# A two-layer graph network: the edges of layer 0 in rounds of 32 tiles, softmax weights read from PSUM

**Profile.** One profiled execution on the slowest core, in us unless ns is written; L12 is line 12 of the kernel. 1 busy time (PEld: TensorE's weight loads), 2 busy tenths in 40 slices (PEclk: granted clock), 3 DMA queues, 4 the chain that ended last, 5 costly groups with the idle time before them and its releaser, 6 DMA issues. The chain is left out here.

```text
span 7109.6 us, 86226 instructions
## 1 busy us (share of the span) xinstructions
PE 4880.7 (69%) x21453; PEld 3481.0 (49%) x21454; DVE 3987.2 (56%) x9527; ACT 2618.7 (37%) x5014; POOL 3196.5 (45%) x3260
## 2 busy tenths in 40 slices
PE   4368375777777778368887733355555556999999
PEld 3246134555555578345555523344444444666565
DVE  4248136988888877311121297466666666445443
ACT  0134003555555533033333331355555553222222
POOL 2641605776677758366666500366666661000000
PEclk8568697888898965588888956677677777999999
DMA  1001147887888877243233315455555552000000
GB/s 50 1 0 32 46 162 230 246 243 234 241 244 246 243 191 178 58 108 90 73 81 82 86 58 177 151 149 148 148 146 147 148 148 84 11 10 10 10 10 11
DMA packets 604088, 840.43 MB, mean 118 GB/s; under 512 B 209556, under 2 KB 406907, under 8 KB 603453
## 3 DMA queue, kind: packets, MB, share of 16 engines
q0 software_dynamic: 159136, 383.90, 20.8%
q1 hardware_dynamic: 306877, 405.04, 17.9%
q10 hardware_dynamic: 137972, 50.36, 3.0%
HBM read 687.43 MB, written 158.32 MB: 119 GB/s over the span
## 5 line engine op out<-in xcount | busy, mean ns | idle before, releaser
L1373 POOL DMA_INDIRECT b_got<-tmp_l_table,b_src x928 | 996.1, 1073 | 450.2 <-issue 261.2
L2477 POOL DMA_INDIRECT w_got<-tmp_l_table,w_src x928 | 882.0, 950 | 516.8 <-issue 255.1
L2726 PE MATMUL w_pa<-w_got,w_hot 128*128 128x264 f32 x1856 | 678.8, 527 | 231.7 <-DVE w_got L2633 138.8
L3208 POOL DMA_INDIRECT t_got<-tmp_f_table,t_src x672 | 635.7, 946 | 406.5 <-DVE t_sums L3286 200.6
L1619 PE MATMUL b_pk<-b_keys,b_hot_t 128*128 x1856 | 555.6, 451 | 284.7 <-issue 178.2
L2726 PEld LDWEIGHTS w_pa<-w_got,w_hot 128*128 128x128 f32 x1856 | 460.6, 261 | 357.2 <-issue 253.6
L1619 PEld LDWEIGHTS b_pk<-b_keys,b_hot_t 128*128 128x128 f32 x1856 | 391.8, 222 | 374.3 <-issue 314.0
L3659 DVE SCALAR_TENSOR_TENSOR l_accs<-l_po,l_prob,l_accs 128x256 f32 (+1 forms) x392 | 173.5, 480 | 564.9 <-PE l_po L3768 564.9
L3330 PE MATMUL t_po<-t_w,t_hid 128*128 128x256 f32 x1568 | 413.9, 413 | 109.4 <-issue 89.4
L1634 PE MATMUL b_pa<-b_got,b_hot 128*128 128x260 f32 x1856 | 483.3, 407 | 4.5 <-ACT b_hot L1401 1.8
L3711 ACT ACTIVATE l_h<-l_ph,l_bn 128x896 f32<-128x896 f32 x224 | 245.1, 1097 | 653.6 <-PE l_ph L3758 653.6
(11 more groups left out here) (578 smaller groups left out, 9738.5 us busy)
## 6 DMA issues: line engine op xcount, KB each, us to landing
tmp_g_acc<-b_acc SPq DMA_DIRECT2D x232, 260.0 KB
w_spread<-tmp_g_rel_rows SPq DMA_DIRECT2D x232, 256.0 KB
t_spread<-tmp_f_rel_rows SPq DMA_DIRECT2D x174, 256.0 KB
b_spread<-tmp_g_rel_rows SPq DMA_DIRECT2D x116, 256.0 KB
e_attr<-in_edge_attr ACTq DMA_DIRECT2D x103, 256.0 KB
tmp_f_experts<-t_y SPq DMA_DIRECT2D x28, 896.0 KB
yl_y<-tmp_f_experts SPq DMA_DIRECT2D x20, 896.0 KB, 11.1
b_got<-tmp_l_table,b_src POOLq DMA_INDIRECT x928
```

The costliest lines, as they stand in the source:

```text
L1373: pool.indirect_dma_start(out=got[:, m % NB, u, :], out_offset=None, in_=T["l0_table"], in_offset=bass.IndirectOffsetOnAxis(ap=src[:, m * ...
L2477: pool.indirect_dma_start(out=got[:, p % 3, u, :], out_offset=None, in_=T["l1_table"], in_offset=bass.IndirectOffsetOnAxis(ap=src[:, p * R ...
L2726: mm = pe.matmul(pa[:, (k * RS + n) % SUMS, 0:WV], hot[:, (k * B4 + b) % 3, u - b * U, :], got[:, k, u, 0:WV], start=(u == 2 * n), stop=(u ...
L3208: pool.indirect_dma_start(out=got[:, g % RING, u, :], out_offset=None, in_=T["f_table"], in_offset=bass.IndirectOffsetOnAxis(ap=src[:, g * ...
```

**Timings so far.**

| | before |
|---|---|
| time, median of 3 runs (range) | 7118.74 us (7117.14 to 7124.67) |
| the profiled execution: its own time, span of its trace | 7111.48 us, 7109.6 us |
| busy share of the whole span | TensorE 69%, VectorE 56%, GpSimd 45%, ScalarE 37% |
| first and last matmul of this stage's sums | 1152.0 us, 2544.4 us |
| tiles and rounds in the stage | 928, 58 |

**Task.**

```python
        e = jnp.einsum('ehd,ehd->eh', q[src], k[dst]) * scale      # 4 heads of 64
        m = jax.ops.segment_max(e, dst, num_segments=n)
        ex = jnp.exp(e - m[dst])
        denom = jax.ops.segment_sum(ex, dst, num_segments=n)
        sa = ex / denom[dst]
        agg = jax.ops.segment_sum(sa[:, :, None] * v[src], dst, num_segments=n)
```

**Patch.** A round takes 32 tiles in place of 16, so there are 29 rounds and the transposed scores fill all 128 lanes. The masks are loaded to all lanes, and the memsets of the unused lanes go. The weights get a PSUM bank of their own (`pw`), from which VectorE reads them; `weight`, its copy on ScalarE and its semaphore go. The ring of sums has two banks in place of three, the ring `hot` keeps four buffers. VectorE now weighs the first six batches of round p in round p itself, after its maximum, and the last two at the start of the next round; the orders of the other engines follow. The gathers and their ring of 12 batches stay as they are.

```diff
--- before.py
+++ after.py
     L, H, C = GRAPH, 4, 64
+    R = 32
+    ROUNDS, RS = L.steps // R, R // 2
...
     HB = 3
+    HOTS = 4
     LOOP = 3
-    TIMES = 18
+    TIMES = 9
+    LATER = 6
     SCALE = C ** -0.5
     BATCHES = ROUNDS * B4
     AS = 4
     FIRST = 2 * RS + 3
-    assert LOOP * B4 % NB == 0 and LOOP * B4 % HB == 0 and ROUNDS == 2 + LOOP * TIMES + 2
...
+        spread = s.sb("spread", [P, 2, 2, U * P], BF16)
         hot_t = s.sb("hot_t", [P, HB, U * P])
         apart = s.sb("apart", [P, 2, U, P], BF16)
-        hot = s.sb("hot", [P, B4, U, P])
+        hot = s.sb("hot", [P, HOTS, U, P])
...
-        weight = s.sb("weight", [P, H + RH])
...
         px = s.ps("px", [P, 512])
-        pa = s.ps("pa", [P, 3, 512])
-        p_one, p_chain, p_tops = px[:, 0:P], px[0:H, P:P + 2 * R], px[:, 2 * P:2 * P + 2 * R]
-        p_fade, p_weight = px[:, 2 * P + 2 * R:2 * P + 2 * R + H], px[:, 2 * P + 2 * R + H:3 * P + 2 * R + H]
+        pw = s.ps("pw", [P, 512])
+        pa = s.ps("pa", [P, 2, 512])
+        p_one, p_chain, p_tops = px[:, 0:P], px[0:H, P:P + 2 * R], px[:, P + 2 * R:P + 4 * R]
+        p_fade, p_weight = pw[:, 0:H], pw[:, H:H + RH]
...
         def load_masks(dma, p):
-            dma.dma_start(early[0:RH, :], mask_rows(p, 0, EARLY)).then_inc(early_in, 16)
-            dma.dma_start(late[0:RH, :], mask_rows(p, EARLY, MASK)).then_inc(late_in, 16)
-            dma.dma_start(of[:, 1:1 + 2 * R], T[L.name + "_links"][bass.ds(p, 1), :].rearrange("a n -> (a n)").partition_broadcast(H)
+            dma.dma_start(early[:, :], mask_rows(p, 0, EARLY)).then_inc(early_in, 16)
+            dma.dma_start(late[:, :], mask_rows(p, EARLY, MASK)).then_inc(late_in, 16)
+            dma.dma_start(of[:, 1:1 + 2 * R], T[L.name + "_links"].rearrange("a n -> (a n)")[bass.ds(p * 2 * R, 2 * R)].partition_broadcast(H)
                           ).then_inc(links_in, 16)
...
             def spread_rows(p, h):
 
-                half = 2 * p + h
+                half = B4 // 2 * p + h
                 if not isinstance(half, int) or half >= 2:
                     sp.wait_ge(rows_apart, 2 * (half - 2) + 2)
-                sp.dma_start(spread[:, h, :, :], rel_flat[bass.ds(half * (R // 2 * P), R // 2 * P)].rearrange("(b e) -> b e", b=B4 // 2)
-                             .partition_broadcast(P)).then_inc(spread_in[h], 16)
+                sp.dma_start(spread[:, h % 2, :, :], rel_flat[bass.ds(half * (2 * U * P), 2 * U * P)].rearrange("(b e) -> b e", b=2)
+                             .partition_broadcast(P)).then_inc(spread_in[h % 2], 16)
...
-            def round_(p, two_ahead, behind, two_behind):
+            def round_(p, two_ahead, ahead, now_, behind):
+                if ahead:
+                    spread_rows(p + 1, 2)
+                if behind:
+                    for q in range(LATER - 1, RS // 2):
+                        store(p - 1, q)
+                if ahead:
+                    spread_rows(p + 1, 3)
+                if now_:
+                    store(p, 0)
                 if two_ahead:
                     spread_rows(p + 2, 0)
-                if two_behind:
-                    store(p - 2, RS // 2 - 1)
+                if now_:
+                    store(p, 1)
                 if two_ahead:
                     spread_rows(p + 2, 1)
-                if behind:
-                    for q in range(RS // 2 - 1):
-                        store(p - 1, q)
-
-            for h in range(2):
-                spread_rows(1, h)
-            round_(0, True, False, False)
-            round_(1, True, True, False)
-            with sp.Fori(2, ROUNDS - 2) as p:
-                round_(p, True, True, True)
-            for p in range(ROUNDS - 2, ROUNDS):
-                round_(p, False, True, True)
-            round_(ROUNDS, False, True, True)
-            round_(ROUNDS + 1, False, False, True)
+                if now_:
+                    for q in range(2, LATER - 1):
+                        store(p, q)
...
-                act.wait_ge(spread_in[b // 2], 16 * (p + 1))
+                act.wait_ge(spread_in[b // 2 % 2], 16 * (B4 // 4 * p + b // 4 + 1))
...
-                if not isinstance(p, int) or p:
-                    act.wait_ge(summed, 2 * (m - B4) + 2)
-                act.activation(hot[:, b, :, :], apart[:, b % 2, :, :], ACT.Relu, scale=-1.0, bias=K["ones"][:, 0:1]).then_inc(hot_ready, 1)
+                if not isinstance(m, int) or m >= HOTS:
+                    act.wait_ge(summed, 2 * (m - HOTS) + 2)
+                act.activation(hot[:, b % HOTS, :, :], apart[:, b % 2, :, :], ACT.Relu, scale=-1.0, bias=K["ones"][:, 0:1]).then_inc(hot_ready, 1)
...
             def round_(p, at, two_ahead, ahead, now_, behind):
-                if ahead:
-                    make_hot_t(p + 1, at + 1, 3)
+                def hot_t_of(b):
+                    if ahead:
+                        make_hot_t(p + 1, at + 1, b)
+
+                def hot_of(b):
+                    if now_:
+                        make_hot(p, b)
+                        if b + 1 < B4:
+                            make_apart(p, b + 1)
+
                 if behind:
-                    make_hot(p - 1, 1)
-                    make_apart(p - 1, 2)
-                if two_ahead:
-                    make_hot_t(p + 2, at + 2, 0)
-                if behind:
-                    make_hot(p - 1, 2)
-                    make_apart(p - 1, 3)
-                if two_ahead:
-                    make_hot_t(p + 2, at + 2, 1)
+                    make_hot(p - 1, B4 - 1)
+                if now_:
+                    make_apart(p, 0)
+                hot_t_of(1)
+                hot_t_of(2)
                 if now_:
                     act.wait_ge(drop_ready, p + 1)
                     act.activation(fade[:, :], drop[:, :], ACT.Exp, scale=SCALE).then_inc(fade_ready, 1)
-                if behind:
-                    make_hot(p - 1, 3)
+                hot_of(0)
                 if now_:
-                    make_apart(p, 0)
                     act.wait_ge(diff_ready, p + 1)
                     act.activation(exps[:, :], now[:, :], ACT.Exp, scale=SCALE).then_inc(exp_ready, 1)
-                    make_hot(p, 0)
-                    act.wait_ge(weights_out, p + 1)
-                    act.activation(weight[:, :], px[:, 2 * P + 2 * R:2 * P + 2 * R + H + RH], ACT.Copy).then_inc(weights_ready, 1)
-                if ahead:
+                if ahead and now_:
                     load_masks(act, p + 1)
+                hot_of(1)
+                hot_t_of(3)
+                hot_of(2)
+                hot_t_of(4)
+                hot_of(3)
+                hot_t_of(5)
+                hot_of(4)
+                hot_t_of(6)
+                hot_t_of(7)
+                hot_of(5)
                 if two_ahead:
-                    make_hot_t(p + 2, at + 2, 2)
-                if now_:
-                    make_apart(p, 1)
+                    make_hot_t(p + 2, at + 2, 0)
+                hot_of(6)
...
-            dve.memset(one[:, :, RH:P], 0.0)
-            dve.memset(early[:, :], 0.0)
-            dve.memset(late[:, :], 0.0)
...
                 dve.scalar_tensor_tensor(faded_acc[:, :].rearrange("p (h v) -> p h v", v=V),
-                                         weight[:, 0:H].unsqueeze(2).broadcast_to((P, H, V)), 1.0,
+                                         p_fade.unsqueeze(2).broadcast_to((P, H, V)), 1.0,
                                          acc[:, AS - 1, :].rearrange("p (h v) -> p h v", v=V), ALU.add, ALU.mult).then_inc(faded, 1)
 
             def weigh(p, b, k):
 
                 rows = got[:, k, :, D:ROW].rearrange("p u (h v) -> p u h v", h=H)
-                w = weight[:, H + b * U * H:H + (b + 1) * U * H].rearrange("p (u h) -> p u h", h=H)
+                w = p_weight[:, b * U * H:(b + 1) * U * H].rearrange("p (u h) -> p u h", h=H)
                 dve.tensor_tensor(rows, rows, w.unsqueeze(3).broadcast_to((P, U, H, V)), ALU.mult).then_inc(rhs_ready, 1)
 
...
-                dve.scalar_tensor_tensor(acc[:, n % AS, :], before, keep[:, bass.ds(g, 1)], pa[:, (at * RS + n) % 3, 0:WV], ALU.mult, ALU.add
+                dve.scalar_tensor_tensor(acc[:, n % AS, :], before, keep[:, bass.ds(g, 1)], pa[:, n % 2, 0:WV], ALU.mult, ALU.add
...
-            def round_(p, at, turn, ahead, now_, behind, two_behind):
-
...
-                if two_behind:
-                    add(p - 2, at - 2, RS - 2)
-                    add(p - 2, at - 2, RS - 1)
-                if behind:
-                    dve.wait_ge(weights_ready, p)
-                weigh_of(0)
-                if behind:
-                    fade_last(p - 1)
-                score_of(0)
+                weigh_later(LATER)
                 if now_:
                     spans(p)
-                weigh_of(1)
-                adds(0, 1)
-                weigh_of(2)
+                adds_later(10, 11)
+                weigh_later(LATER + 1)
                 if now_:
                     chains(p)
```

(185 more changed lines are left out.)

22 lines of the change are left out of this document (12 added, 10 removed).

**Predicted.** VectorE sets the pace: two old rounds cost 49.6 us, a new one 37.3 for batches, 3.8 for the maximum and 4.2 idle, 45.3; 29 rounds save 125 us, some taken back for the gather ring: 7015 us, 6950 to 7095.

**Outcome.** About level: a run takes 0.31% more time than it did.

| | before | after |
|---|---|---|
| time, median of 24 runs (range) | 7110.62 us (7095.28 to 7134.3) | 7140.43 us (7106.54 to 7151.76) |
| ratio, 95% interval | | 1.0031 (1.0022 to 1.0041) |
| the profiled execution: its own time, span of its trace | 7111.48 us, 7109.6 us | 7132.29 us, 7130.4 us |
| start of the first and last matmul of the stage's sums | 1152.4 us, 2544.4 us | 1148.7 us, 2554.5 us |

By the ratio, which is that of the means, the kernel became 22 us slower (0.0031 x 7110); the two medians differ by 29.8 us. The stage itself grew from 1392.0 to 1405.8 us between its first and last sum, 13.8 of the 20.8 us by which the two traced spans differ (1152.0 us, given above for the first matmul before, is the start of its weight load).

The account below looks back on a forecast made before the run.

Parts of the forecast that it names:

- 4.3 us in each of 29 rounds, 125 us: VectorE in the stage: a new round takes 4.3 us less than two old ones, 125 us saved over 29 rounds.
- 45.3 forecast: Time of a new round of eight batches on VectorE, 45.3 us against 49.6 us for two old rounds.
- Idle time of a new round is 4.2 us, below the 5.6 of two old ones: VectorE's waits for the chain and other idle time in a new round: 4.2 us, against 5.6 us in two old rounds.
- the chain from the maximum to the weights: Maximum, exponentials and turned weights, with about 7.8 us of VectorE's work to hide behind; its waits are within the 4.2 us.
- The mis-sized term: VectorE's idle time in a new round, chain waits included, put at 4.2 us.
- VectorE's smaller work: VectorE's work in a new round: 37.3 us for eight batches and an estimated 3.8 us for the maximum.
- Two banks for the sums fit, since 4.6 us lie between adds of successive batches: PSUM ring of sums: two banks suffice, as about 4.6 us lie between adds of successive batches.
- Reading the weights from PSUM costs nothing: VectorE's weighing: no cost expected, since the multiply reading PSUM takes 1218 ns and the one from SBUF 1235 ns.
- GpSimd with 43.4 us for 32 tiles is near the pace; the strongest way to no gain is a full ring of gathers, 7171 us: GpSimd standing still through the 8 us chain: 51.4 us a round, 1.8 more than 49.6, 7171 us; slower overall had 0.09.
- The sign: Direction of the whole kernel's time: chances 0.86 for faster by over 0.2%, 0.05 for within 0.2%, 0.09 for slower.

**Why the prediction was wrong.**

**The main cause.** The forecast took VectorE's busy time, 708.92 of 800 us, to mean that VectorE sets the pace, so that work taken off it is time saved: 4.3 us in each of 29 rounds, 125 us. This step failed. The work did go: VectorE's busy time fell by 62 us in 800 us of the stage, yet the same 129 batches passed, since its idle time rose by the same 62 us, from 91 to 153. By the adds that open a round, 32 tiles took 49.6 us, against 49.4 in the kernel before (two rounds of 16) and against 45.3 forecast. And it fails in the kernel before by itself: with 1.09 us of VectorE's work left out of each of its 58 rounds, 63 us in all, the kernel took 0.9977 of its time (0.9966 to 0.9988), 16 us less. A quarter of the removed work was saved, by the interval 8 to 24 of 63 us. As an estimate by that rate, the 125 us forecast would have been 32 us (16 to 48), before the new order paid for anything.

**What sets the pace instead.** Both engines go through a fixed order, and each waits for the other: VectorE's scores, its adds and its maximum for what TensorE writes to PSUM, TensorE's sums and expansions for VectorE's reads. That this loop sets the pace is argued from where the waits stand, and no run shows it alone. The pace answers to both sides only in part. With half of TensorE's large matmuls (expansions of the keys and sums) left out, which took 99 and 86 us of 800 off its busy time since the granted clock fell too (0.90 to 0.70, 0.89 to 0.66), the kernel before took 0.9942 of its time and the changed one 0.9961; with useless matmuls put where TensorE idles the changed one took 1.0112. The clock is not the cause as far as the profile's modelled ends tell: TensorE's large matmuls were busy 569.5 us in 800 after and 580.2 before. Nor are the DMA engines: they moved 240 GB/s, and 252 in the kernel before with the matmuls left out. Of the 53 us that adds and scores wait more, 33 are waits whose signal came 2.9 to 5.5 us after the recorded end of TensorE's matmuls. A page of the Trainium skill, "Perfetto Trace Analysis", section "Identifying the Most-Contended Engine", says that the engine with the highest occupancy is the most contended and is to be optimized first. By occupancy that is VectorE here (0.89); the quarter that its removed work was worth disagrees with reading this as the gain of each microsecond.

**"Idle time of a new round is 4.2 us, below the 5.6 of two old ones."** It was 9.5 us (153.2 us over 16.1 rounds of 32 tiles). The forecast worked out one place to wait, the chain from the maximum to the weights, and put all other idle time with it into one figure without rows. In the trace the copy in that chain waits 14.3 us in 800; the adds (73.6 us before, 103.8 after) and the scores (4.0 and 27.2) wait more. The mis-sized term is worth 5.3 us a round, more than the whole 4.3 us of forecast gain; VectorE's smaller work, 40.1 us a round (646.85 over 16.1), was forecast about right at 41.1.

**"Two banks for the sums fit, since 4.6 us lie between adds of successive batches."** Wrong. In the kernel before, two banks alone cost 0.53% (0.32 to 0.73), 37 us: once a round TensorE waits up to 3.8 us for an add (83.1 us in 32 waits), and once a round an add waits for its sum (59.7 us in 32). The mean distance of the adds says nothing about the one place in a round where the bank is wanted sooner. In the changed kernel itself TensorE waits 85.8 us in 800 for adds, but what the third bank would give back there was not timed with the weights left in PSUM.

**"Reading the weights from PSUM costs nothing."** Right. The weighing took 1228 ns from PSUM and 1235 from SBUF, and the kernel with two banks and weights in PSUM took 1.0037 of the time before, against 1.0053 with two banks alone. "VectorE: DVE Perf Modes" of the Trainium skill, section "Why PSUM operands drop a tier", has PSUM operands limited to the plain rate for fp32; the trace agrees in that this fp32 multiply was no faster from SBUF.

**"GpSimd with 43.4 us for 32 tiles is near the pace; the strongest way to no gain is a full ring of gathers, 7171 us."** The sign came true but not by this way. A gather fell from 1077 to 948 ns, and GpSimd idled 311 us of 800. With 16 gather buffers for 12 the changed kernel took 1.0054 of the time before, where it took 1.0031 with 12 on another chip, and GpSimd idled 310.5 us all the same. The ring did bind in one version: rounds of 32 with three banks waited 60.7 us in 800 for gathers. There too 16 buffers left the time as it was (1.0077 with 16, 1.0078 with 12), with 88.3 us of waiting for TensorE's signals in place of it.

**What stays open.** That the kernel gained nothing is accounted for by the waiting; what made it 22 us slower was not isolated. Rounds of 32 alone, with three banks and the weights copied as before, took 1.0078 (1.0047 to 1.0108) of the time before, 55 us more, though they also spare VectorE half of its small operations. The ring of gathers does not account for that, as 16 buffers left it as it was; leaving matmuls out was not tried in this version. The parts do not seem to add either: 1.0078 for this one and 1.0037 for the other two together would give 1.0115, and all together took 1.0031, though on another chip. So it is shown that VectorE's saved work turned into waiting for what TensorE writes. Which property of the new order lengthens that waiting, and why TensorE's signals come so long after the recorded ends, is not.

**What to carry to other kernels.**

Where two engines hand results to each other in a fixed order, a busy share of 0.89 does not price a removed microsecond: leave a known piece of the busiest engine's work out of the old kernel and time it, and use that rate (here 16 of 63 us, by the interval 8 to 24) for the forecast. A ring that is cut from three banks to two is judged by the place in a round where a bank is wanted soonest after its last reader, not by the mean distance. A part of a change can cost time by itself where the whole gain was expected of it (here 55 us), so a verdict on a part needs its own run, and a comparison between two parts needs them on one chip.

**What the runs showed of the hardware.**

TensorE's results reach the other engines long after the recorded end of its matmuls. In the version with rounds of 32, three banks and 16 gather buffers, first the timeline of TensorE (start us, duration us, engine, line, operation), then that of all engines at the moment of release:

```profile
1834.53 1.89 PE L1651 MATMUL b_pk<-b_keys,b_hot_t 128*128 x8
...
1838.90 3.64 PE L1666 MATMUL b_pa<-b_got,b_hot 128*128 128x260 f32 x8 [2.48 <-DVE b_got L1547]
1842.34 2.00 PE L1651 MATMUL b_pk<-b_keys,b_hot_t 128*128 x8
1848.04 0.48 PE L1651 MATMUL b_pk<-b_keys,b_hot_t 128*128 x1 [3.71 <-ACT b_hot_t L1397]
```

```profile
1846.57 1.22 DVE L1492 TENSOR_TENSOR b_got<-b_pk,b_got 128x1024 f32<-128x1024 f32 x1 [6.80 <-remote]
1846.57 0.72 ACT L1395 ACTIVATE b_hot_t<-b_spread,const_minus_col 128x512 f32<-128x512 bf16 x1 [6.26 <-remote]
1846.93 0.94 POOL L1382 DMA_INDIRECT b_got<-tmp_l_table,b_src  x1 [2.41 <-remote]
```

The score at 1846.57 reads the expansion recorded from 1834.53 to 1836.42, ten microseconds earlier. Even the last matmuls before the release are recorded as ended at 1844.34 (1842.34 + 2.00). VectorE, ScalarE and GpSimd, after 6.80, 6.26 and 2.41 us of idling, all went on within 0.4 us of 1846.57, 2.2 us after it. The trace's semaphore records have the signals of that expansion, of the sums recorded from 1838.90 and of the expansion recorded from 1842.34 at 1846.55, 1846.61 and 1846.67 (two sums), and 1846.76 us. The profile itself says that the ends of matmuls are modelled, and "Perfetto Trace Analysis" of the Trainium skill, in its summary of the profiler window per engine type, has the window of a TensorE instruction end at an estimate, with the travel of the semaphore outside. The sums and the second expansion are recorded with 3.64 and 2.00 us of work and cannot have run in the 0.21 us between these signals, so at least some of the signals were held back; whether the matmuls also ended later than recorded, and what held the signals, no run here tells. The 6.80 us are the longest of the 25 waits called remote that cost the scores of this version 88.3 us.

GpSimd's gathers took 1077 ns on the mean before and 948 after, though nothing in the instruction changed. The mean hides two kinds. In the timeline of the kernel before, GpSimd first and then VectorE:

```profile
1702.66 0.95 POOL L1373 DMA_INDIRECT b_got<-tmp_l_table,b_src  x1 [0.30 <-issue]
1703.91 1.91 POOL L1373 DMA_INDIRECT b_got<-tmp_l_table,b_src  x1 [0.30 <-issue]
```

```profile
1703.78 1.23 DVE L1533 TENSOR_TENSOR b_got<-b_got,b_weight 128x1040 f32<-128x1040 f32 x1
```

This gather started 0.13 us after a weighing and took 1.91 us in place of 0.95. Of 259 gathers between 1300 and 1700 us, 40 took 1.41 to 1.95 us, and all 40 started during a weighing from SBUF, the earlier in it the longer; one that started near a weighing's end, or before it, kept to between 0.94 and 1.16 us. With the weights in PSUM none of 261 took over 1.12 us. "SBUF — State Buffer" of the Trainium skill, section "SBUF: two separate sides", says that a VectorE operation with two SBUF inputs and a GpSimd operation that reads SBUF exclude each other on a shared pair of ports. The trace agrees: the weighing has two inputs in SBUF before, and one in SBUF and one in PSUM after. It brought no time here: GpSimd waits for free buffers anyway, and idled 311.1 us in 800 with the shorter gathers for 242.0 with the longer.
